# A two-layer recurrent tower on one core: the tile loop takes in two unrolled tiles, and zero matmuls are added on TensorE up to the fifth step

**Profile.** The page is one execution under the profiler, slowest core; times in us unless marked ns, Lnnn a source line. Parts: engine busy times, 40 slices in busy tenths (PEclk is TensorE's granted clock), DMA queues, the critical chain, the costliest instruction groups (busy, mean ns, idle before and its releaser), DMA issues.

```text
span 338.6 us, 29003 instructions
## 1 busy us (share of the span) xinstructions
PE 286.7 (85%) x12848; PEld 221.3 (65%) x12848; DVE 177.5 (52%) x904; ACT 144.7 (43%) x706; POOL 56.6 (17%) x135
## 2 busy tenths in 40 slices
PE   5487877777869999999999999999999987777765
PEld 5365656565647777777777777777777766555543
DVE  1124444443545666565756565656566654444443
ACT  1124443423535545455545454546464544334321
POOL 2201030210211303030303030303030300200000
PEclk9569999979999999999999999999999999999965
DMA  7301010100100101010101010101010100000000
GB/s 211 69 2 41 5 40 6 39 4 8 43 5 4 35 4 35 4 35 4 35 4 35 4 35 4 35 4 35 4 35 4 35 6 4 7 8 4 10 2 11
DMA packets 7132, 7.68 MB, mean 23 GB/s; under 512 B 4836, under 2 KB 5926, under 8 KB 7087
## 3 DMA queue, kind: packets, MB, share of 16 engines
q0 software_dynamic: 1280, 4.72, 4.9%
q1 hardware_dynamic: 4780, 2.04, 2.5%
q10 hardware_dynamic: 1026, 0.25, 0.3%
HBM read 6.48 MB, written 0.52 MB: 21 GB/s over the span
## 4 chain that ended last, share of the span: by engine, by line
PE 67%; issue 11%; DVE 11%; ACT 8%; DMA 2%; POOL 1%; POOLq 0%; DVEq 0%
PE pre L465 50%; DVE z L347 9%; ACT hid L268 8%; PE bank_u L472 6%; PE bank_t L477 4%; PE bank_f L477 2%; PE bank_a L477 2%; DMA window<-in_table,row_now 2%; PE bank_a L472 1%; PE bank_f L505 1%; PE bank_t L472 1%; DMA ids_sb<-in_ids 0%; DVE actc L427 0%; POOL window L221 0%; PE bank_f L472 0%
## 5 line engine op out<-in xcount | busy, mean ns | idle before, releaser
L465 PE MATMUL pre<-whh,hid 128*32 128x64 f32 (+3 forms) x8192 | 217.7, 224 | 30.3 <-issue 12.8
L347 DVE STREAM_TRANSPOSE z<-pre 128x64 f32<-128x64 f32 x512 | 127.8, 250 | 140.6 <-PE pre L465 126.1
L465 PEld LDWEIGHTS pre<-whh,hid 128*32 128x32 f32 (+3 forms) x8192 | 138.7, 100 | 81.2 <-ACT hid L268 46.2
L268 ACT ACTIVATE hid<-z 128x16 f32<-128x16 f32 x512 | 110.5, 216 | 170.5 <-DVE z L347 161.9
L465 PE MATMUL pre<-wih_sb,hid 128*32 128x64 f32 x1024 | 40.0, 222 | 1.9 <-issue 1.9
L472 PE MATMUL bank_u<-x2T,w_sb 65*32 65x128 f32 x512 | 26.2, 282 | 1.2 <-issue 0.9
L465 PEld LDWEIGHTS pre<-wih_sb,hid 128*32 128x32 f32 x1024 | 25.3, 112 | 2.4 <-issue 2.2
L465 PE MATMUL pre<-wih_sb,xT 66*32 66x64 f32 x512 | 22.4, 223 | 2.0 <-issue 1.7
L472 PE MATMUL bank_a<-conv_sb,winT 128*32 128x64 f32 (+1 forms) x640 | 21.6, 227 | 0.3 <-ACT winT L277 0.3
L465 PE MATMUL pre<-bias,ones 128*32 128x64 f32 x512 | 21.5, 221 | 0.4 <-issue 0.4
L219 POOL COPY row_now<-start_row 128x1 uint32 (+1 forms) x16 | 2.9, 183 | 113.2 <-PE bank_a L477 111.1
(11 more groups left out here) (68 smaller groups left out, 219.1 us busy)
## 6 DMA issues: line engine op xcount, KB each, us to landing
whh<-in_whh SPq DMA_DIRECT2D x2, 256.0 KB, 3.4
out<-o_sb SPq DMA_DIRECT2D x16, 32.0 KB, 1.8
wih_sb<-in_wih SPq DMA_DIRECT2D x1, 256.0 KB, 3.4
window<-in_table,row_now POOLq DMA_INDIRECT x16, 3.7
w_sb<-in_w SPq DMA_DIRECT2D x2, 128.0 KB
sel_f<-in_sel SPq DMA_DIRECT2D x1, 144.0 KB
conv_sb<-in_conv_w ACTq DMA_DIRECT2D x1, 128.0 KB
bias<-in_bias_rows SPq DMA_DIRECT2D x1, 128.0 KB, 3.9
```

The lines of the kernel that those rows point to most:

```text
L268: nc.scalar.activation(hid[l][:, :, BATCH * (slot + 1):BATCH * (slot + 2)], z[l][:, :, BATCH * q:BATCH * (q + 1)], ACT.Tanh).then_inc(stat ...
L347: nc.vector.transpose(z[l][:], pre[l][slot // SUB % 2][:, 0:D].rearrange("p (c x) -> p c x", c=KT)).then_inc(turned[l], 1)
L465: last = mm(dst[32 * j:32 * j + left.shape[-1], 0:D], left, right[:, j * D:(j + 1) * D], start=start, stop=stop, skip_group_check=True)
```

**Starting point.**

| | before |
|---|---|
| time, median of 3 | 341.59 us (340.61 to 343.08) |
| profiled execution | 340.75 us, span 338.6 us |
| TensorE matmul busy | 286.7 us (85%) |
| share of the chain that ended last: TensorE / issue / VectorE / ScalarE | 67% / 11% / 11% / 8% |
| granted TensorE clock, 2.00 to 9.50 us | 1.00 |
| granted clock, 10.00 to 23.00 us | 0.50 |
| granted clock, 23.50 to 68.00 us | 1.00 |
| granted clock, 68.00 to 76.00 us | 0.79 |
| granted clock, 84.00 to 132.00 us | 1.00 |
| granted clock, 326.00 us to the end | 0.50 |
| starts of the first four layer-0 steps on TensorE | 15.40, 16.68, 17.92, 19.18 us |
| starts of three steps at full clock | 24.62, 25.68, 26.70 us |

**Task.**

```python
h = _L0_tok_ref(x, emb, W, b)             # out = einsum(emb[clip(x + offsets)], W) + b
# RNN layer, twice:  h = jnp.tanh(p_t + h @ W_hh.T)  for each of 256 steps
h = h + _L0_attn_ref(_layernorm(h), ...)
h = h + _L0_ffn_ref(_layernorm(h), ...)   # softmax, top 2 of 8, gelu(x @ w1 + b1) @ w2 + b2
```

**Modification.** The loop runs over periods 2 to 14 instead of 3 to 13, so periods 2 and 14 are no longer straight code. Period 14 thereby gathers a 17th set of rows (a repeat of the last tile's token numbers), which nothing reads. The wait for the expert weights moves from period 2 to period 1. The zero matmuls at the start become 102 instead of 48; 10, 30 and 4 more of them stand at three places of period -1; and in each of the first five steps of period 0 follow 24 small ones.

```diff
-        FIRST = [..., (1, {**FULL, "f2": False}), (2, FULL)]
+        FIRST = [..., (1, {**FULL, "f2": False})]
-        LAST = [(TILES - 2, {**FULL, "gather": False}), (TILES - 1, {**FULL, "a": False, "gather": False}), ...]
+        LAST = [(TILES - 1, {**FULL, "a": False, "gather": False}), ...]
-        LOOP = (3, TILES - 2)
+        LOOP = (2, TILES - 1)
...
-            KEEP_START = 48
+            KEEP_START = 102
...
-            for n in range(KEEP_START):
-                mm(pre[0][0][:, 128:256], zeros[:], zeros[:], start=(n == 0), stop=(n == KEEP_START - 1))
+            def keep_clock(n):
+                for x in range(n):
+                    mm(pre[0][0][:, 128:256], zeros[:], zeros[:], start=(x == 0), stop=(x == n - 1))
+            keep_clock(KEEP_START)
...
+                    if isinstance(i, int) and i == -1 and w in (14, 27, 30):
+                        keep_clock({14: 10, 27: 30, 30: 4}[w])
...
                     if l1_here(has, s):
                         recurrent(1, i, s, slot1)
+                    elif has["l0"]:
+                        for x in range(6):
+                            by_rows(bank_u[:, 0:128], zeros[:], zeros[:], start=True, stop=True)
```

More of the change, by code:

```diff
@@ L71, in build @@
         warm = sb("warm", [1, 1])
-        ids_sb = sb("ids_sb", [TOK, TILES], I32)
-        start_f = sb("start_f", [TOK, TILES])
-        start_row = sb("start_row", [TOK, TILES], U32)
+        ids_sb = sb("ids_sb", [TOK, TILES + 1], I32)
+        start_f = sb("start_f", [TOK, TILES + 1])
+        start_row = sb("start_row", [TOK, TILES + 1], U32)
         row_now = sb("row_now", [TOK, 1], U32)
@@ L147, in build @@
         FIRST = [(-1, only(a=True, gather=True)), (0, only(l0=True, l1_new=True, a=True, gather=True)),
-                 (1, {**FULL, "f2": False}), (2, FULL)]
-        LAST = [(TILES - 2, {**FULL, "gather": False}), (TILES - 1, {**FULL, "a": False, "gather": False}), (TILES, only(l1_old=True, f1=True, f2=True)),
+                 (1, {**FULL, "f2": False})]
+        LAST = [(TILES - 1, {**FULL, "a": False, "gather": False}), (TILES, only(l1_old=True, f1=True, f2=True)),
                 (TILES + 1, only(f2=True))]
-        LOOP = (3, TILES - 2)
+        LOOP = (2, TILES - 1)
         def periods(eng, body):
@@ L557, in filler @@
                         reach(pe, index_done, i - 1)
+                        if isinstance(i, int) and i == 1:
+                            pe.wait_ge(ld_moe, 16 * 7)
+                            pe.wait_ge(moe_ready, 1)
                         pe.wait_ge(state_ready[1], 16 * (t + 1))
@@ L566, in filler @@
                         pe.wait_ge(x2T_sb, t + 1)
-                        if isinstance(i, int) and i == 2:
-                            pe.wait_ge(ld_moe, 16 * 7)
-                            pe.wait_ge(moe_ready, 1)
                         by_rows(logit_ps, x2T[:], router_sb[:], start=True, stop=True).then_inc(logit_done, 1)
@@ L627 @@
     a = {
-        "ids": v["x"].T.reshape(TILES, TOK).T,
+        "ids": np.concatenate([v["x"].T.reshape(TILES, TOK), v["x"].T.reshape(TILES, TOK)[-1:]]).T,
         "table": np.concatenate([np.repeat(emb[:1], PAD, 0), emb, np.repeat(emb[-1:], PAD, 0)]),
```

**After the run.** The edit cost 21.8% of the run time.

The changed kernel takes 417.26 us (median of 4 runs, 414.61 to 419.29) against 341.9 us beside it: ratio 1.2179, 95% interval 1.2131 to 1.2228, 75 us slower. The profiled execution took 415.76 us.

What follows compares the result with a forecast made beforehand. The prediction took the recurrent chain, with TensorE's in-order queue ahead of each step, to set the end. From 341.9 us, -9.3 us at the loop and +0.3 us at the start gave 333 us, 8 in 10 between 329 and 337.5 us.

Steps and rivals of the forecast that it cites:

- inside the loop a tile takes 17.34 us: In the loop: a tile's time read from the kernel before, against 41.8 us for two tiles in straight code.
- counter-case: Loop entry at tile 2, exit at tile 14: refill costs as much as the straight code replaced; 345 us. No separate chance.
- tiles 2 and 14 are cheaper inside the loop: Loop: about 5 us of tile 14's straight-code excess and about 4.3 us of tile 2's issue go away, together -9.3 us.
- The zeros at the start: Before step 1: +3.8 us or no cost, less about 1.6 us from a full clock; +2.2 or -1.6 us, held +0.3.
- the second case: Start: the zeros' rate doubles on a longer run, they just fill the gaps of 2.51 and 2.30 us; sum -1.6 us.
- the small zeros fit into a step's idle time: First steps of period 0: the small zeros fit into the idle 0.6 us of a step.
- the extra gather is off the path: Period 14's added gather of rows: it is off the path; no size given.

**Why the prediction was wrong: a loop pass does not have a price of its own.**

The main cause. TensorE's instructions are brought in blocks of 256, and the changed kernel's loop body, 1,636 instructions, begins so late in a block that it reaches place 66 of an eighth one. It is fetched anew in every other pass; before, it touched seven blocks and stayed. Each pair of passes costs 14 us more than the 34.7 us that it took before, about 11 us in stops for instructions and the rest mostly in work at a lower granted clock. Thirteen passes hold six such pairs, about 84 us; less the 10 to 13 us that the longer loop brings where its body fits, this is the measured +75 us. It was shown four ways. With 36 of the 102 leading zero matmuls left out, which moves the body by 72 instructions and changes nothing else, the kernel took 330.8 us instead of 417.3. The kernel before with 60 more leading zeros, which lets its body reach the eighth block, took 415.3 against 344.8 beside it. The kernel before with 64 small matmuls more inside the loop and none more ahead of it took 416.6 against the same 344.8. And the instruction queue brought 27 blocks in the kernel with 36 zeros fewer and 81 in the changed one: nine more for each pair.

The step that failed was "inside the loop a tile takes 17.34 us", carried over to the loop after the change, where a pair of passes took 48.6 us. The number was right for the kernel before, where no block was fetched in ten passes, and it holds to about 0.1 us for every kernel here whose body fits. But the body fitted by 48 instructions. To touch only seven blocks it could begin anywhere up to place 156 of a block, and it began at 108. The change takes an unrolled tile from ahead of the loop and adds 436 instructions of zeros there. The start thereby comes 1,165 instructions earlier, which, against five whole blocks of 1,280, is 115 places later within a block: place 223. None of the terms asked where the body would lie.

The prediction's counter-case, a refill of the loop on its entry and exit and 345 us in all, had the right mechanism in the wrong place. Entry and exit did not take the gain away: with the longer loop alone the kernel took 333.0 us. The refill came in every other pass.

That tiles 2 and 14 are cheaper inside the loop, put at 9.3 us, was right: with the longer loop alone the kernel took 333.0 us against 343.4 beside it, 10.4 us less, and 8.9 us less than the 341.9 us beside the changed kernel. A tile has six to seven edges of blocks, and in straight code TensorE stops at many of them. In tile 14 of the kernel before, TensorE's chain has five such stops, 4.9 us in all (start us, us):

```profile
286.07 1.25 issue
...
290.08 0.96 issue
...
293.78 0.99 issue
...
297.49 0.74 issue
...
300.95 1.00 issue
```

The Trainium skill, Runtime: NRT & Kernel Launch, section Instruction fetch mechanics, calls the cost of crossing a block "mostly hidden"; in the straight code of this trace it is not.

The zeros at the start were put at +2.2 us if they ran at the rate of before, past the waits that they fill, or at -1.6 us if their rate doubled, together +0.3 us. They measured nothing: with the zeros alone the ratio to the kernel before is 0.9975 (0.9931 to 1.002). Their rate did rise on the longer run, as the second case had it, but only late. TensorE's timeline after:

```profile
2.02 8.39 PE L461 MATMUL pre<-zeros 128*128 128x128 bf16 x102 [2.02 <-DVE zeros L328]
...
15.63 0.41 PE L469 MATMUL pre<-whh,hid 128*8 128x64 f32 x16
...
20.94 0.42 PE L469 MATMUL pre<-whh,hid 128*16 128x64 f32 x16 [0.17 <-ACT hid L268]
```

The 102 zeros took 8.39 us, 54 more in 3.5 us more than the 48 of before: about 12 began in each us up to 7 us, and 22 from 8 us on. The granted clock reads 1.00 in both stretches, but its first record in this trace begins at 7.34 us, so what it was until then is not shown. The first step began 0.2 us later than before, at 15.63 us; the sixth began 0.9 us earlier, at 20.94 against 21.84 us, with the clock held at 1.00. The lead is gone before the end of the tile: the norm that VectorE does for tile 1's rows in between came at 31.53 us, before at 31.54. TensorE had stopped for issue for 1.5 us between 16 and 32 us, before for 0.3 us. That the small zeros fit into a step's idle time and that the extra gather is off the path was right; the kernel with both and 36 leading zeros fewer took 330.8 us.

**What to carry to other kernels.**

Before a change to anything ahead of a large loop, or inside it, count the loop's instructions on TensorE and where its body begins and ends in the blocks of 256; no other engine's code was counted here. If the queue that brings instructions is quiet inside the loop, the loop's price holds only as long as the body stays within the blocks that it has. Here a fitting change looked 22% slower for the lack of 72 instructions' shift, and either half of it tried alone would not have shown it; a kernel that uses seven of the blocks to within 48 places needs a re-check of the fetch count after every edit.

**What the runs showed of the hardware that was not expected.**

In the kernel before, TensorE jumped back over the seven blocks of its loop ten times without a fetch (none between 100.62 and 276.47 us). The Trainium skill, Runtime: NRT & Kernel Launch, section Instruction fetch mechanics, says that a taken branch to a target outside the current two pages forces a fetch; here that did not hold for TensorE while its blocks lasted.

In the changed kernel a jump back whose target has to be fetched stops TensorE for 4.3 to 4.8 us, and then everything behind it is brought again: nine fetches, although the body touches eight blocks. That the ninth is the block behind the loop, and that it drives out the first, is inferred from the count and from the pass that follows; no view names a fetched block. No fetch follows a refilled pass until the free pass behind it ends, which is why the loss comes in every other pass. What decides this stays open: the first pass of the changed kernel, filled from straight code, is followed by a free one, but that of the kernel before with 60 more leading zeros is followed at once by nine fetches.

Where the limit lies is open. With the body's end at place 2 of the eighth block one run took 334.06 us with no fetch from the second pass on; another took 358.59 us and left no trace. At places 66, 71 and 79 fetches came back in every pair of passes. What happens in between was not tried.
